# Reciprocals in PSUM, weight rounding in four places, and a second pass with the ffn product turned

**Trace summary.** How to read it: one execution, slowest core, us unless ns; L and a number is a source line. 1 busy time by engine, 2 the same in 40 slices (tenths; PEclk the granted TensorE clock), 3 DMA queues, 4 the chain that set the end, 5 groups by cost and what they waited for, 6 DMA issues and landing times. The chain is left out here.

```text
span 338.9 us, 7962 instructions
## 1 busy us (share of the span) xinstructions
PE 294.4 (87%) x3050; PEld 238.4 (70%) x3050; DVE 266.1 (79%) x573; ACT 173.0 (51%) x287; POOL 216.2 (64%) x276
## 2 busy tenths in 40 slices
PE   6899995999999999899999999999999999535552
PEld 3768784878788779788787887798898777323331
DVE  2656589489789799797897897996886766679995
ACT  4368571555763774575566647735733743034420
POOL 4546944577867967966787679678574565235551
PEclk9899797799999999999999999997996999955555
DMA  7720020020020020110200200200000000001114
GB/s 245 218 62 26 16 69 2 0 82 2 2 81 4 0 82 3 40 44 2 82 0 2 82 3 2 81 2 2 0 4 2 0 2 2 0 2 55 55 54 125
DMA packets 7887, 13.03 MB, mean 38 GB/s; under 512 B 1309, under 2 KB 4138, under 8 KB 7850
## 3 DMA queue, kind: packets, MB, share of 16 engines
q1 hardware_dynamic: 7850, 12.53, 12.6%
HBM read 10.10 MB, written 2.42 MB: 37 GB/s over the span
## 5 line engine op out<-in xcount | busy, mean ns | idle before, releaser
L859 POOL TENSOR_TENSOR probs_low<-probs,probs_high 111x888 f16<-111x888 f32 (+1 forms) x44 | 80.2, 1841 | 14.2 <-ACT probs_high L689 14.2
L986 DVE TENSOR_REDUCE row_max<-scores 111x8 f32<-111x888 f32 (+1 forms) x44 | 45.3, 1047 | 7.2 <-PE scores L507 7.2
L820 POOL TENSOR_TENSOR var_eps<-mean_var,eps_col 111x1 f32<-111x1 f32 (+1 forms) x44 | 8.9, 202 | 61.8 <-DVE mean_var L1000 37.3
L689 ACT ACTIVATE probs<-scores 111x888 f32<-111x888 f32 (+1 forms) x44 | 39.6, 899 | 11.3 <-PE scores L474 11.3
L689 ACT ACTIVATE probs_high<-scores 111x888 f16<-111x888 f32 (+1 forms) x44 | 39.6, 901 | 0.0
L361 PE MATMUL bank<-w_tok_high,x_high 128*111 128x256 f32 (+1 forms) x120 | 36.1, 301 | 0.6 <-DVE h L946 0.5
L361 PE MATMUL bank<-w_tok_low,x_high 128*111 128x256 f32 (+1 forms) x120 | 34.6, 288 | 0.0
L361 PE MATMUL bank<-w_tok_high,x_low 128*111 128x256 f32 (+1 forms) x120 | 34.4, 286 | 0.0
L1019 DVE TENSOR_REDUCE weighted<-bank 111x68 f32<-111x204 f32 (+1 forms) x88 | 27.4, 362 | 8.0 <-PE bank L398 8.0
L837 POOL TENSOR_TENSOR x_low<-x_sb,x_high 128x666 fp32r<-128x666 f32 (+1 forms) x20 | 31.4, 1574 | 2.8 <-ACT x_high L624 2.8
L676 ACT ACTIVATE attn_high<-bank 128x222 fp32r<-128x222 f32 (+1 forms) x22 | 7.7, 350 | 41.8 <-PE bank L445 41.7
(11 more groups left out here) (142 smaller groups left out, 867.1 us busy)
## 6 DMA issues: line engine op xcount, KB each, us to landing
x_sb<-x_groups SPq DMA_DIRECT2D x22, 333.0 KB, 2.9
out<-h SPq DMA_DIRECT2D x10, 192.0 KB
w_tok_sb<-w_tok SPq DMA_DIRECT2D x2, 384.0 KB, 4.3
out<-h SPq DMA_DIRECT2D x10, 30.0 KB
w_k_sb<-w_k SPq DMA_DIRECT2D x1, 256.0 KB, 7.8
w_q_sb<-w_q SPq DMA_DIRECT2D x1, 256.0 KB, 7.9
w_v_sb<-w_v SPq DMA_DIRECT2D x1, 256.0 KB, 8.2
w_ffn_sb<-w_ffn SPq DMA_DIRECT2D x1, 256.0 KB, 7.4
```

Of the source, the lines that this page charges most:

```text
L689: ins = act.activation(dst[:, :, 0:n].rearrange("p (j s) t -> p j s t", j=2), scores[b][0:n, :, 0:4 * ROWS].rearrange("p j (s t) -> p j s ...
L859: pool.tensor_tensor(slots_of(probs_low, b, n), probs[0:n, part, 0:n], slots_of(probs_high, b, n), ALU.subtract).then_inc(probs_low_ready, 1)
L986: dve.tensor_reduce(row_max[0:n, b * 8:(b + 1) * 8].rearrange("p (j s) -> p j s", j=2), scores[b][0:n, :, 0:4 * ROWS].rearrange("p j (s t) ...
```

**Old kernel.**

| What | Number |
|---|---|
| median of 3 runs (lowest to highest) | 343.43 us (342.71 to 345.56) |
| the profiled execution's own time, and its span | 340.66 us, 338.9 us |
| busy over the span: PE, DVE, ACT, POOL | 87%, 79%, 51%, 64% |
| 100 to 130 us (first pass), 30 us: PE, DVE, ACT, POOL busy; granted clock | 29.11, 26.43, 18.20, 23.77 us; 1.00 |
| 47 to 55 us, 8 us: PE, DVE busy; granted clock | 5.10, 7.90 us; 1.00 |
| 55 to 62 us, 7 us: PE, DVE busy; granted clock | 5.90, 5.67 us; 0.56 |
| 302 to 334 us (second pass), 32 us: PE, DVE, ACT, POOL busy; granted clock | 17.65, 31.36, 11.51, 17.24 us; 0.50 |
| second pass, mean of one: ACT scaling L741, ACT copy L737, DVE magic L1128 | 718, 543, 1051 ns |

**Task.**

```python
h = tok(x, W, b) + pos                      # 64 x 36 x 256
h = concat([cls_tok, h], axis=1)            # 64 x 37 x 256
h = h + attn(layernorm(h))                  # 16 heads of 16 features, causal, softmax, projection
# ffn, on layernorm(h):
scale  = min(448 / max(abs(x)), 448)        # one scale for x, one for the weights
x_fp8  = clip(x * scale, -448, 448).astype(float8_e4m3fn)
acc    = x_fp8 @ w_fp8.T
h = h + (acc * (1/x_scale * 1/w_scale) + bias).astype(bfloat16)
```

**Modification.** The reciprocals of the softmax sums are written to PSUM instead of SBUF, and the division is a tensor_tensor that reads them there. In odd steps the two k_parity operations stay where they were, while k_high and k_low move behind the second layer norm. The ffn weights are rounded in four pieces at steps 2, 4, 6 and 8 instead of in one block at step 1. In the second pass ScalarE writes a second scaled copy of the input, 2^20 times larger, from which one VectorE operation makes the magic number; VectorE alone adds and subtracts it. The product is formed with its features on partitions, ScalarE applies scale and bias there, TensorE turns the result back into PSUM in bfloat16, and VectorE adds the residual from PSUM. GpSimd has no work in the second pass. The bias is loaded as two columns.

```diff
+        def inverse_sums(n):
+            return bank[0][0:n, 448:448 + HEADS]
...
-                dve.reciprocal(inv_sum[0:n, :], weighted[0:n, :, HEAD:VW].rearrange("p h d -> p (h d)")).then_inc(sum_inverted, 1)
+                dve.reciprocal(inverse_sums(n), weighted[0:n, :, HEAD:VW].rearrange("p h d -> p (h d)")).then_inc(sum_inverted, 1)
...
-                dve.scalar_tensor_tensor(out=attn[0:n, :, :], in0=weighted[0:n, :, 0:HEAD], scalar=1.0,
-                                         in1=inv_sum[0:n, :].rearrange("p (h o) -> p h o", o=1).to_broadcast([n, HEADS, HEAD]),
-                                         op0=ALU.mult, op1=ALU.mult).then_inc(attn_ready, 1)
+                dve.tensor_tensor(attn[0:n, :, :], weighted[0:n, :, 0:HEAD],
+                                  inverse_sums(n).rearrange("p (h o) -> p h o", o=1).to_broadcast([n, HEADS, HEAD]),
+                                  ALU.mult).then_inc(attn_ready, 1)
...
                     if runs(i, 1):
-                        split_keys(i + 1, (q + 1) % 4 // 2)
+                        parity_keys(i + 1)
                     if runs(i, -2):
                         second_layernorm(i - 2)
+                    if runs(i, 1):
+                        split_keys(i + 1, (q + 1) % 4 // 2)
...
-            inside = {0: scale_weights, 1: quantize_weights}
+            inside = {0: scale_weights, 2: weight_exponents, 4: weight_magic, 6: weight_sums, 8: round_weights}
...
# second pass, TensorE
+            def ffn_products(u, p):
+                pe.wait_ge(y_t_copied, u + 1)
+                wait(pe, ffn_ready, u - 1)
+                y_t = y_fp8_t[p][:, :, :].rearrange("p (k c) t -> p c k t", k=2)
+                for half in range(HALVES):
+                    for c in range(HALVES):
+                        mm = pe.matmul(scores[p][:, 0, half * 2 * ROWS:(half + 1) * 2 * ROWS],
+                                       w_fp8[:, c, half * 128:(half + 1) * 128], y_t[:, c, :, 0:ROWS],
+                                       start=(c == 0), stop=(c == HALVES - 1))
+                mm.then_inc(ffn_done, 1)
+            def turn_ffn(u, p):
+                pe.wait_ge(ffn_ready, u + 1)
+                wait(pe, residual_added, u - 1)
+                back = scores[p][:, 1, :].bitcast(BF16)
                 for k in range(2):
                     for c in range(HALVES):
-                        mm = pe.matmul(scores[p][0:ROWS, 0, k * DIM:(k + 1) * DIM], y_fp8_t[p][:, 2 * k + c, 0:ROWS],
-                                       w_fp8[:, c, :], start=(c == 0), stop=(c == HALVES - 1))
-                mm.then_inc(ffn_done, 1)
+                        s = (2 * k + c) * 128
+                        mm = pe.transpose(back[0:ROWS, s:s + 128], ffn_t[p][:, c, k, :], ident_bf[:, :])
+                mm.then_inc(ffn_turned, 1)
+            def ffn_pair(u, p):
+                turn_rounded(u, p)
+                if u > 0:
+                    turn_ffn(u - 1, 1 - p)
+                ffn_products(u, p)
...
# second pass, ScalarE
             def scale_pair(u, p):
                 wait(act, y_summed, u - 1)
+                act.activation(y_shifted[p][:, :], normed[:, 2 * u:2 * u + 2, :].rearrange("p g d -> p (g d)"), ACT.Copy,
+                               scale=shift_scale[0:ROWS, :])
                 act.activation(y_scaled[p][:, :], normed[:, 2 * u:2 * u + 2, :].rearrange("p g d -> p (g d)"), ACT.Copy,
                                scale=fp8_scale[0:ROWS, 1:2]).then_inc(y_scaled_done, 1)
+            def add_bias(u, p):
+                act.wait_ge(ffn_done, u + 1)
+                wait(act, ffn_turned, u - 1)
+                for c in range(HALVES):
+                    ins = act.activation(ffn_t[p][:, c, :, :], scores[p][:, 0, c * 2 * ROWS:(c + 1) * 2 * ROWS].rearrange("p (k t) -> p k t", k=2),
+                                         ACT.Identity, bias=bias_cols[:, c:c + 1], scale=unscale[:, 0:1])
+                ins.then_inc(ffn_ready, 1)
+            def ffn_step(u, p):
                 copy_turned(u, p)
                 if u + 3 < PAIRS:
                     scale_pair(u + 3, 1 - p)
+                add_bias(u, p)
...
# second pass, VectorE (GpSimd's round_pair and add_residual are gone)
             def exponents(u, p):
                 dve.wait_ge(y_scaled_done, u + 1)
+                upper = y_shifted[p][:, :].bitcast(I16).rearrange("p (d two) -> p d two", two=2)[:, :, 1:2]
                 dve.tensor_scalar(y_magic[p][:, :].bitcast(I16).rearrange("p (d o) -> p d o", o=1), upper,
-                                  0x7F80, None, ALU.bitwise_and).then_inc(y_exponent, 1)
+                                  0x7F80, 0x0040, ALU.bitwise_and, ALU.bitwise_or).then_inc(y_exponent, 1)
+            def add_magic(u, p):
+                dve.wait_ge(y_exponent, u + 1)
+                dve.scalar_tensor_tensor(out=y_sum[p][:, :], in0=y_magic[p][:, :], scalar=SMALLEST, in1=y_scaled[p][:, :],
+                                         op0=ALU.max, op1=ALU.add).then_inc(y_summed, 1)
+            def round_pair(u, p):
+                dve.wait_ge(y_summed, u + 1)
+                wait(dve, y_turned, u - 1)
+                dve.scalar_tensor_tensor(out=y_fp8[p][:, :, :].rearrange("p g d -> p (g d)"), in0=y_magic[p][:, :], scalar=SMALLEST,
+                                         in1=y_sum[p][:, :], op0=ALU.max, op1=ALU.subtract).then_inc(y_rounded, 1)
+            def add_residual(u, p):
+                dve.wait_ge(ffn_turned, u + 1)
+                hu = h[:, 2 * u:2 * u + 2, :]
+                back = scores[p][:, 1, :].bitcast(BF16)[0:ROWS, 0:2 * DIM].rearrange("p (g d) -> p g d", g=2)
+                dve.tensor_tensor(hu, back, hu, ALU.add).then_inc(residual_added, 1)
...
+            def round_and_add(u, p):
                 if u + 1 < PAIRS:
                     exponents(u + 1, 1 - p)
-                    magic_numbers(u + 1, 1 - p)
-                if u > 1:
-                    finish(u - 2, p)
+                    add_magic(u + 1, 1 - p)
+                if u > 0:
+                    add_residual(u - 1, 1 - p)
                 if u + 1 < PAIRS:
-                    add_magic(u + 1, 1 - p)
+                    round_pair(u + 1, 1 - p)
```

More of the change, by code:

```diff
@@ L63 @@
 FP8_MAX = 448.0
+MAGIC_SHIFT = 2.0 ** 20
+SMALLEST = 1.5 * 2.0 ** 14
 SCORE_SCALE = (DIM ** -0.5) ** 2 * HEAD ** -0.5
@@ L100, in vit_block @@
                 "w_q_high", "w_q_low", "w_k_high", "w_k_low", "w_v_high", "w_v_low", "w_proj_high", "w_proj_low")]
-        row_add_sb, row_pos_sb, ffn_bias_sb = [sb(f"{n}_sb", [ROWS, DIM]) for n in ("row_add", "row_pos", "ffn_bias")]
+        row_add_sb, row_pos_sb = [sb(f"{n}_sb", [ROWS, DIM]) for n in ("row_add", "row_pos")]
+        bias_cols = sb("bias_cols", [128, HALVES])
         ident_sb = sb("ident_sb", [128, 128])
@@ L148, in vit_block @@
         weighted = sb("weighted", [ROWS, HEADS, VW])
-        inv_sum = sb("inv_sum", [ROWS, HEADS])
         attn = sb("attn", [ROWS, HEADS, HEAD])
@@ L160, in vit_block @@
         unscale = sb("unscale", [128, 1])
+        shift_scale = sb("shift_scale", [128, 1])
         w_t = sb("w_t", [128, HALVES * DIM])
@@ L164, in vit_block @@
         w_fp8 = sb("w_fp8", [128, HALVES, DIM], BF16)
+        y_shifted = [sb(f"y_shifted{p}", [ROWS, 2 * DIM]) for p in range(2)]
         y_scaled = [sb(f"y_scaled{p}", [ROWS, 2 * DIM]) for p in range(2)]
@@ L169, in vit_block @@
         y_fp8_t = [sb(f"y_fp8_t{p}", [128, 4, 112], BF16) for p in range(2)]
-        ffn = [sb(f"ffn{p}", [ROWS, 2, DIM], BF16) for p in range(2)]
+        ffn_t = [sb(f"ffn_t{p}", [128, HALVES, 2, ROWS], BF16) for p in range(2)]
         bank = [ctx.enter_context(nc.psum_tensor(f"bank{b}", [128, 512], F32)) for b in range(4)]
@@ L212, in vit_block @@
             sem(n) for n in ("scale_step", "w_step", "w_ready", "x_scale_ready")]
[L213 to L217, removed]
+        y_scaled_done, y_exponent, y_summed, y_rounded = [
+            sem(n) for n in ("y_scaled_done", "y_exponent", "y_summed", "y_rounded")]
+        y_turned, y_t_copied, ffn_done, ffn_ready, ffn_turned = [
+            sem(n) for n in ("y_turned", "y_t_copied", "ffn_done", "ffn_ready", "ffn_turned")]
+        shift_scale_ready, residual_added, stored = sem("shift_scale_ready"), sem("residual_added"), sem("stored")
         def groups(n):
@@ L257, in pass_two @@
                 step(u, u % 2)
[L259 to L267, removed]
         EVEN_ROWS = 96
@@ L308, in _ @@
             sp.dma_start(w_proj_sb[:, :, :], w_proj).then_inc(late_weights_loaded, 16)
-            sp.dma_start(ffn_bias_sb[:, :], ffn_bias).then_inc(late_weights_loaded, 16)
+            sp.dma_start(bias_cols[:, :], ffn_bias[0:1, :].rearrange("o (c p) -> p (o c)", p=128), allow_slow_non_contiguous=True).then_inc(late_weights_loaded, 16)
             load_patches(3, 1)
@@ L315, in store @@
             def store(u, p):
-                wait_sums(sp, u)
+                sp.wait_ge(residual_added, u + 1)
                 if u < PAIRS - 1:
```

(64 more changed lines are left out.)

**After the run.** Change in run time: -5.0%.

The changed kernel takes 326.75 us (median of 4 runs, 326.38 to 328.25) against 344.5 us before, measured beside it (342.71 to 345.96): the ratio is 0.9495, with a 95% interval of 0.9434 to 0.9557. The time lies inside the predicted range of 325 to 336 us; the gain of 17.75 us is larger than the 13.5 us of the sum. Medians are over all executions; leaving out those more than 1.5% above their kernel's fastest moves none of them by more than 0.7 us, apart from the first run of the kernel with the reciprocals in SBUF.

The account below looks back on a forecast made before the run. The prediction took TensorE to bound the first pass and VectorE the second. Savings of 4.5 us (division), 4 (weight rounding) and 5 (second pass) made 13.5 us, for a forecast of 330 us, range 325 to 336.

Parts of the forecast that it names:

- the sum: Whole kernel: 4.5 us for the division, 4 for the weight rounding and 5 for the second pass, 13.5 us saved.
- The weight rounding: First pass: spreading the block of four operations gives back about 5 us, less one for later stretched pieces: net 4.
- the wait of 3.2 us: First pass: the block of four weight-rounding operations costs TensorE 3.2 us in one wait.
- pieces that would be stretched later: First pass: of the about 5 us from spreading the weight rounding, later stretched pieces return one.
- The division: First pass, attention: with the reciprocals in PSUM, TensorE's wait in every second step goes, about 4.5 us over the pass.
- The second pass: Bounded by VectorE before; 3.01 us a pair falls to 2.5, and ten intervals save about 5 us.
- VectorE's four operations: Second pass: one masking of 0.41 us and three operations of about 0.68 us, 2.45 us a pair.
- ScalarE's terms: Second pass: two scalings of 0.72 us, a copy of 0.54, two bias pieces of about 0.35; about the same as VectorE.
- the chain through a pair: Second pass: rounding, turn, copy, product, bias, turn and addition, some 4 us at clock 0.5; adds a little per pair.
- the two terms of the first pass: First pass: 4.5 us from the division's wait and net 4 us from spreading the weight rounding.
- the kernel gets slower because the chain doesn't overlap between pairs: Second pass: at 4.5 us a pair it grows by 15 us, to about 350 us; chance of slower 0.03.
- TensorE bounds the first pass: First pass: TensorE is busy in nearly all of it and stops only where a VectorE result comes late.

**Why the prediction came out as it did.**

The main cause of the gain is that VectorE no longer stands still behind GpSimd in the first pass, so that TensorE no longer runs dry behind VectorE. With the changes of the first pass alone the kernel took 331.24 us against 343.69 before, 12.4 us less; the new second pass takes it on to 326.75.

**The weight rounding** was put at 4 us, and this term was mis-sized: with the four operations put back in one block, and nothing else, the kernel took 334.62 us, 7.9 more than the changed one. The prediction took the wait of 3.2 us, put about 2 us on the clock and gave one back for pieces that would be stretched later. The wait was right. None of the pieces is stretched in its new place (0.42, 0.42, 0.68 and 0.68 us), where GpSimd has only operations of one column just then, so nothing comes back.

The clock took more than 2 us. With the block put back, the step with the wait took 3.5 us more than in the changed kernel, and the step behind it, in which TensorE hardly paused, 15.04 us in place of 11.11. That second step had a granted clock of 0.50 up to 61.9 us, right behind the wait, and again from 68.8 to 72.1 us, where TensorE had worked for 13 us without a gap of more than 0.1 us. The first stretch accounts for 2.4 us of the step's 3.9 and the second for 1.7, if half of the time at 0.50 is lost (an estimate). So about 6 us are the block's wait and the clock right behind it, and 6.1 us is also what the kernel before lost to the changed one in these two steps. What starts the later stretches at 0.50, and so how much of the 7.9 us the block really costs, is open. The granted clock was 1.00 in the stretch with the wait and 0.50 in the busy one after it: what an idle stretch costs is not seen in that stretch. The Trainium skill says the same in "TensorE: Matmul & The Clock Gate", section "HAM oscillation — how this bites in real kernels": idle gaps on TensorE are paid for once more by cold work afterwards. The trace agrees for the first stretch: the patch matmuls behind the block follow each other every 0.21 us, where those ahead of it take 0.12. For the second there was no idle gap ahead.

**The division** was put at 4.5 us for the reason that the runs confirm. With the reciprocals back in SBUF and the instruction otherwise the same, it took 1.74 us inside GpSimd's subtraction where it takes 0.39 with them in PSUM, and the kernel took 330.44 us, 3.7 more. Five divisions were stretched in that run and seven in the kernel before, and each made its step about 0.9 us longer (12.3 us in place of 11.4; one of the seven, of 1.18 us, only 0.5). So the term is about 6 us for the kernel before (an estimate from these steps), and 4.5 was low. The prediction read the wait of TensorE's matmuls, 4.3 us; the wait of the weight load ahead of them, from 62 to 270 us before, was longer:

```profile
PEld bank L445 <- DVE attn L1032: 5.6, 7, 0.9
```

The Trainium skill gives the mechanism in "SBUF — State Buffer", section "SBUF: two separate sides": a VectorE instruction with two SBUF inputs and a GpSimd instruction that reads SBUF take a shared pair of ports for their whole length, and the other one blocks. The trace agrees: the division that began 0.15 us after the subtraction ended about 0.3 us after it.

**The second pass** was put at 5 us, on 2.5 us a pair; it takes 2.67 us a pair, and between the largest value and the end the traces show 42.5 us before and 39.4 after, 3.1 us less (with the second pass of before put back the median rose by 4.5 us). VectorE's four operations were sized rightly: 0.42, 0.69, 0.69 and 0.68 us. Two things were not. ScalarE's terms (two scalings of 0.72, a copy of 0.54, two bias pieces of 0.35) add up to 2.68 us and not to about VectorE's 2.45; it was busy for 2.57 us a pair, as its operations overlap a little. The bias pieces in it were low: they take 0.526 us (mean) where a plain copy of the same 222 columns takes 0.354. Unlike the copy they read their scale and bias from SBUF, and they also write another type. "ScalarE: Activation LUTs" of the Trainium skill, section "What ACT_TABLE_LOAD costs", states 93 ns for each such operand, so two make about 0.19 us more by that page, an estimate; the measured difference is 0.17. And the prediction put the chain through a pair at some 4 us and let it add "a little" to what the engines need. In fact that chain takes 5.34 us, and because the residual of a pair stands ahead of the rounding two pairs later in VectorE's order, it closes into a round trip for two pairs: 2.67 us a pair, which is the bound. With ScalarE relieved of one of its two scalings a pair still took 2.61 us; with the rounding moved ahead of the residual as well it took 2.46.

**The sum** came near the measured time partly by luck: the second pass was put about 2 us too high, and the two terms of the first pass, 8.5 us together, too low, as the first pass brought 10.8 us in the traces and 12.4 by the times.

**What else was said.** That the kernel gets slower because the chain doesn't overlap between pairs did not come: two pairs are under way at once. That TensorE bounds the first pass was right, and its wait for the division is gone.

Putting the weight rounding, the reciprocals and the second pass back one by one costs 7.9, 3.7 and 4.5 us, 16.1 us in all, of the 17.75 measured. Each of these may be off by 2 us or so, as the median of the kernel before moved from 344.5 to 342.61 us between the runs, so that the sum comes near is no proof of its parts; how much of the rest belongs to the new order of the keys was not tried by itself.

**What to carry to other kernels.**

Where VectorE feeds the engine that bounds the kernel, look for instructions of one line that take three times as long in some steps as in others, see what GpSimd does at that moment, and move one of the operands to PSUM or the instruction to where GpSimd has only short operations. Price an idle stretch of TensorE by the step behind it too, at the clock granted there. And in a pipeline over pairs, follow one pair through all engines and see whether an in-order queue closes the chain before trusting the busy sums.

**What the runs showed that was not expected.**

- An idle stretch of about 3.2 us on TensorE, itself at a granted clock of 1.00, was followed by busy work at 0.50 up to 61.9 us. But the clock also fell to 0.50 where TensorE had worked for 13 us without a gap of more than 0.1 us (68.8 to 72.1 us in the same trace), and in the changed kernel in the midst of such work (156.8 to 160.1 us).
- A VectorE tensor_tensor of 111 x 256 takes 0.39 us inside a GpSimd subtraction if one input lies in PSUM, and 1.74 us if both lie in SBUF.
- The delay goes both ways: beside the four spread pieces of the weight rounding, a GpSimd operation on one column took 0.35, 0.35, 0.62 and 0.62 us, where it takes 0.19 us elsewhere.
- A ScalarE operation on 128 x 222 from PSUM takes 0.526 us with scale and bias read from SBUF, and 0.354 us as a plain copy (which writes another type).
